# A recurrence on one core: transfers by column halves, block borders run like the inside, the broadcast of r in quarters

## The edit

Four things change in the recurrence. Each transfer of a block is divided by column halves, with a semaphore for each half: the loads become two, and the stores of half 0 wait for half 0 alone. At a border the z products, the scaling and the broadcasts of the next block's groups are placed as inside a block, that is among the steps of the block's last groups. The broadcast of r for a group and half, one matmul of 512 columns, becomes four of 128 columns, one beside each step. Each half has two PSUM banks for r in place of one, so a broadcast waits for the scaling of two groups earlier.

```diff
-        x1_in = [sem(f"x1_in{p}") for p in range(2)]
-        out_st = [sem(f"out_st{p}") for p in range(2)]
+        x1_in = [[sem(f"x1_in{p}{c}") for c in range(2)] for p in range(2)]
+        out_st = [[sem(f"out_st{p}{c}") for c in range(2)] for p in range(2)]
...
-        r_b = [bank[5], bank[6]]
+        r_b = [[bank[5], bank[6]], [bank[7], bank[0]]]
...
-        def load_x1(sp, blk, p):
-            sp.dma_start(x1_t[p][:], x1_s[bass.ds(blk, 1)].rearrange("o c s t -> (o c) s t")).then_inc(x1_in[p], 16)
+        def load_x1(sp, blk, p, c):
+            cols = slice(c * CC, (c + 1) * CC)
+            sp.dma_start(x1_t[p][:, cols, :], x1_s[bass.ds(blk, 1), :, cols].rearrange("o c s t -> (o c) s t")).then_inc(x1_in[p][c], 16)
...
                     load_r(blk, p)
-                    if stored is not None:
-                        sp.wait_ge(out_st[p], stored)
-                        settle(sp)
-                    load_x1(sp, blk, p)
+                    for c in range(2):
+                        if stored is not None:
+                            sp.wait_ge(out_st[p][c], stored)
+                            settle(sp)
+                        load_x1(sp, blk, p, c)
 
                 def store(blk, p):
+                    src = x1_t[p][:].rearrange("c (b j) t -> c b j t", j=J)
                     for c in range(2):
                         sp.wait_ge(slot_free[c], w * SWEEP + blk * NG + NG + RING)
                         settle(sp)
-                    src = x1_t[p][:].rearrange("c (b j) t -> c b j t", j=J)
-                    for b in range(B):
-                        sp.dma_start(out_v[bass.ds(blk, 1), :, b].rearrange("o c j t -> (o c) j t"), src[:, b]).then_inc(out_st[p], 16)
+                        for b in range(c * B // 2, (c + 1) * B // 2):
+                            sp.dma_start(out_v[bass.ds(blk, 1), :, b].rearrange("o c j t -> (o c) j t"), src[:, b]).then_inc(out_st[p][c], 16)
...
-                def r_piece(g, c):
+                def r_piece(g, u, c):
 
                     q, h = (p, g + skip) if g < n else (1 - p, g - n)
-                    if g in (0, n) and c == 0:
-                        pe.wait_ge(r_in[q], 48 * (loaded if q == p else loaded + 1 - p))
-                    if not isinstance(group, int) or group + g > 0:
-                        pe.wait_ge(th_ok[c], group + g)
-                    pe.matmul(r_b[c][:, 0:GS * CC], pick[:, h], r_t[q][:, :, :, c * (CC // XP):(c + 1) * (CC // XP)]
-                              .rearrange("e x u q -> e u x q"), start=True, stop=True).then_inc(r_ps[c], 1)
+                    if u == 0:
+                        if g in (0, n) and c == 0:
+                            pe.wait_ge(r_in[q], 48 * (loaded if q == p else loaded + 1 - p))
+                        if not isinstance(group, int) or group + g > 1:
+                            pe.wait_ge(th_ok[c], group + g - 1)
+                    i = pe.matmul(r_b[c][g % 2][:, u * CC:(u + 1) * CC], pick[:, h], r_t[q][:, 0, u, c * CC:(c + 1) * CC],
+                                  start=True, stop=True)
+                    if u == GS - 1:
+                        i.then_inc(r_ps[c], 1)
...
-                            if g + 1 < n:
+                            if g + 1 < n or ahead:
                                 z_piece(g + 1, u, c)
-                            if u == 1 and (g + 2 < n or ahead and g + 2 == n):
-                                r_piece(g + 2, c)
-                if ahead:
-                    for u in range(GS):
-                        for c in range(2):
-                            z_piece(n, u, c)
-                    for c in range(2):
-                        r_piece(n + 1, c)
+
+                            of, v = (g + 2, u + GS // 2) if u < GS // 2 else (g + 3, u - GS // 2)
+                            if of < n or ahead:
+                                r_piece(of, v, c)
...
                 def scale(g, c):
...
-                    if g in (0, n) and c == 0:
-                        dve.wait_ge(x1_in[q], 16 * (loaded if q == p else loaded + 1 - p))
+                    if g in (0, n):
+                        dve.wait_ge(x1_in[q][c], 16 * (loaded if q == p else loaded + 1 - p))
...
-                    if g + 2 < n or ahead and g == n - 1:
+                    if g + 2 < n or ahead:
                         for c in range(2):
-                            scale(min(g + 2, n), c)
-                if ahead:
-                    for c in range(2):
-                        scale(n + 1, c)
+                            scale(g + 2, c)
```

More of the change, by code:

```diff
@@ L67, in build @@
     assert J % SG == 0 and IPM % 4 == 0 and ST % T == 0 and SG % XP == 0 and NB % 2 == 0 and CC * GS <= 512
-    assert 3 * NG <= C and WARM % 2 == 0
+    assert 3 * NG <= C and WARM % 2 == 0 and XP == 1 and GS == 4
     assert NC > FIRST + 8 and NC % 8 == 0 and B >= 4 and B % 2 == 0
@@ L353, in scan_dma @@
                         store(2 * k + p, p)
-                        loads(2 * k + 2 + p, p, w * SWEEP + WARM + (2 * k + p + 1) * NG, (stores + k + 1) * 16 * B)
+                        loads(2 * k + 2 + p, p, w * SWEEP + WARM + (2 * k + p + 1) * NG, (stores + k + 1) * 8 * B)
                 for p in range(2):
@@ L357, in scan_dma @@
                 for p in range(2):
-                    sp.wait_ge(out_st[p], (stores + NB // 2) * 16 * B)
-                    settle(sp)
+                    for c in range(2):
+                        sp.wait_ge(out_st[p][c], (stores + NB // 2) * 8 * B)
+                        settle(sp)
         def scan_tensor(pe):
@@ L387, in block_steps @@
                         for c in range(2):
-                            r_piece(g, c)
+                            for u in range(GS):
+                                r_piece(g, u, c)
                         if g == 0:
@@ L392, in block_steps @@
                                     z_piece(0, u, c)
+                    for c in range(2):
+                        for u in range(GS // 2):
+                            r_piece(2, u, c)
                 for g in range(n):
@@ L459, in scale @@
                                       x1_t[q][:, c * CC:(c + 1) * CC, h * GS:(h + 1) * GS].rearrange("p (q x) u -> p u x q", x=XP),
-                                      r_b[c][:, 0:GS * CC].rearrange("p (u x q) -> p u x q", u=GS, x=XP),
+                                      r_b[c][g % 2][:, 0:GS * CC].rearrange("p (u x q) -> p u x q", u=GS, x=XP),
                                       ALU.mult).then_inc(th_ok[c], 1)
@@ L580, in _ @@
             sp.wait_ge(gram_ps, B * NC)
-            load_x1(sp, NB - 1, 1)
+            for c in range(2):
+                load_x1(sp, NB - 1, 1, c)
             store_r(sp, 0)
```

## The program it belongs to

```python
x = x + _L0_conv_ref(_ln_c(x), L0_conv_w_qkv, L0_conv_w_out, L0_conv_b_out, L0_conv_g)
t = _to_tokens(x)
t = t + _L0_ffn_ref(_ln_t(t), L0_ffn_W, L0_ffn_V, L0_ffn_gamma, L0_ffn_beta)

def _L0_ffn_ref(x, W, V, gamma, beta):
    Wx = jnp.einsum('bti,hi->bth', x, W)
    ...                                  # batch norm of Wx over all tokens, gamma, beta
    def step(yt, wx_t):
        yt = jax.nn.sigmoid(wx_t + yt @ V.T)
        return (yt, yt)
    _, ys = jax.lax.scan(step, y0, jnp.swapaxes(Wx, 0, 1))
    return jnp.swapaxes(ys, 0, 1)
```

## Where the time went without the edit

| what | value |
|---|---|
| time, median of 3 runs (lowest to highest) | 5048.64 us (5047.34 to 5053.07) |
| profiled execution: its time / its span | 5051.68 us / 5049.9 us |
| granted TensorE clock, mean of the span | 0.989 |
| span of the recurrence, first load of r to the end | 3830 to 5050 us |
| busy 4050 to 4070 us (inside a block): PE / DVE / ACT / POOL | 20.00 / 9.41 / 14.05 / 15.06 of 20 us |
| busy 4150 to 4170 us (a border): PE / DVE / ACT / POOL | 19.06 / 7.94 / 11.89 / 12.33 of 20 us |
| PE instructions in the same two stretches | 165 / 142 |

### One profiled run, no edit

One profiled execution on the slowest core, in us unless ns is written; L12 is line 12 of the kernel. 1 busy time (PEld: TensorE's weight loads), 2 busy tenths in 40 slices (PEclk: granted clock), 3 DMA queues, 4 the chain that ended last, 5 costly groups with the idle time before them and its releaser, 6 DMA issues. The chain is left out here.

```text
span 5049.9 us, 147380 instructions
## 1 busy us (share of the span) xinstructions
PE 4850.0 (96%) x38766; PEld 4491.2 (89%) x38766; DVE 4028.0 (80%) x13465; ACT 3900.6 (77%) x10328; POOL 3787.5 (75%) x5133
## 2 busy tenths in 40 slices
PE   7999999999999999999999999999986999999996
PEld 6799999999999999999999999899876999999996
DVE  7899999999999999999999999999964444444442
ACT  5788888888888888888888888888874666666664
POOL 6688887888887878888887888888762666666764
PEclk9999999999999999999999999999998999999998
DMA  2355555555555545555554555555475689888897
GB/s 59 94 147 149 143 146 143 145 145 146 144 147 143 148 142 146 146 142 149 143 148 141 147 144 147 143 146 149 134 199 223 167 243 262 211 240 243 248 244 158
DMA packets 1692439, 821.25 MB, mean 163 GB/s; under 512 B 1095328, under 2 KB 1623584, under 8 KB 1689936
## 3 DMA queue, kind: packets, MB, share of 16 engines
q1 hardware_dynamic: 1690528, 816.80, 57.5%
q10 hardware_dynamic: 1584, 0.79, 0.1%
HBM read 413.17 MB, written 270.01 MB: 135 GB/s over the span
## 5 line engine op out<-in xcount | busy, mean ns | idle before, releaser
L502 POOL TENSOR_TENSOR x_t<-x_t,y 128x512 f32<-128x512 f32 x512 | 769.3, 1527 | 425.4 <-ACT y L436 425.4
L436 ACT ACTIVATE y<-bank,zbias 128x128 f32<-128x128 f32 x2112 | 776.9, 368 | 387.7 <-PE bank L402 255.5
L458 DVE TENSOR_TENSOR th_t<-x_t,bank 128x512 f32<-128x512 f32 x528 | 528.6, 1042 | 645.0 <-PE bank L373 563.8
L402 PE MATMUL bank<-y,VT 128*128 128x128 f32 x4216 | 869.2, 289 | 11.0 <-issue 10.3
L380 PE MATMUL bank<-th_t,WzT 128*128 128x128 f32 x4224 | 805.2, 277 | 13.0 <-DVE th_t L458 12.8
L662 PEld LDWEIGHTS bank<-WqT,xh 128*128 128x128 f32 x4096 | 538.7, 192 | 245.3 <-issue 245.3
L402 PEld LDWEIGHTS bank<-y,VT 128*128 128x128 f32 x4216 | 671.6, 189 | 59.7 <-issue 13.2
L787 ACT ACTIVATE thT<-bank,srstd 128x128 f32<-128x128 f32 x1920 | 548.6, 369 | 191.2 <-POOL srstd L878 190.9
L805 ACT ACTIVATE onT<-bank,orstd 128x128 f32<-128x128 f32 x1920 | 548.9, 369 | 135.9 <-POOL orstd L897 135.3
L380 PEld LDWEIGHTS bank<-th_t,WzT 128*128 128x128 f32 x4224 | 635.5, 193 | 20.3 <-DVE th_t L458 20.2
L919 POOL TENSOR_TENSOR rstd<-veps,minus_half 128x4 f32<-128x4 f32 x512 | 531.4, 1038 | 76.2 <-POOL veps L915 1.2
(11 more groups left out here) (150 smaller groups left out, 11285.5 us busy)
## 6 DMA issues: line engine op xcount, KB each, us to landing
xin<-in_x SPq DMA_DIRECT2D x512, 256.0 KB, 2.9
qin<-q_image SPq DMA_DIRECT2D x512, 256.0 KB, 2.7
x2in<-in_x SPq DMA_DIRECT2D x512, 256.0 KB, 2.9
x_scratch<-x1o SPq DMA_DIRECT2D x1024, 128.0 KB, 2.1
out<-x_t SPq DMA_DIRECT2D x256, 512.0 KB, 6.6
r_t<-r_scratch SPq DMA_DIRECT2D x51, 32.0 KB, 2.1
r_scratch<-rS SPq DMA_DIRECT2D x3, 256.0 KB, 20.9
r_scratch<-rS ACTq DMA_DIRECT2D x3, 256.0 KB, 21.5
```

The lines of the kernel that those rows point to most:

```text
L402: pe.matmul(z_b[c][g % 2][:, u * CC:(u + 1) * CC], VT[:], last, start=False, stop=(u == GS - 1), skip_group_check=True).then_inc(pre_ps[c], 1)
L436: act.activation(y[c][:, g % RING, u, :], z_b[c][g % 2][:, u * CC:(u + 1) * CC], ACT.Sigmoid, bias=zbias[:]).then_inc(y_sb[c], 1)
L458: dve.tensor_tensor(th_t[c][:, g % 2].rearrange("p u (x q) -> p u x q", x=XP), x1_t[q][:, c * CC:(c + 1) * CC, h * GS:(h + 1) * GS].rearra ...
L502: pool.tensor_tensor(dst, dst, y[c][:, g % RING, :, :].rearrange("p u (x q) -> p q x u", x=XP), ALU.add).then_inc(slot_free[c], 1)
```

## On the chip

Slower: a run takes 0.91% more time than it did.

The changed kernel took 5094.4 us (median, 5092.6 to 5096.42) beside 5049.86 us for the kernel before on the same chip: 1.0091 times, with a 95% interval of 1.0077 to 1.0105. It is 45 us slower, 0.9%, and clear of the noise. The profiled execution took 5096.42 us, its span is 5094.6 us, and the first r is loaded at about 3829 us, as before; all of the loss lies in the recurrence.

The account below looks back on a forecast made before the run. It took TensorE and the transfers as nearly equal bounds, with transfers remaining at 70.1 us a block. Gains of about 1 us in 14 blocks and 5 us at both ends made 24 us, 20 counted: 5028 us, between 5006 and 5058.

Parts of the forecast that it names:

- This step: TensorE's groups: a quarter of r costs 0.055 us, so a group becomes about 4.05 us and a block 65 us.
- the way to the other side: TensorE: each quarter's 0.10 us weight load unhidden beside its 0.055 us; group 4.8 us, kernel about 5125 us; slower: chance 0.15.
- The weaker form: TensorE: only the load sets the pace, 0.10 us a quarter; a block takes about 70 us and little changes.
- the border, 4 to 5 us a block: TensorE at the change of blocks: near 4.7 us of steps without products between them, taken away by the change.
- the limit that remains: Stores, load behind them and work until the next stores: the transfers will not follow TensorE, about 70.1 us a block.
- This ring: From a block's stores through load, scaling and rest of the group to the next stores: about 70.1 us a block.
- Its 65.4 us: Transfers before the change: from the first store at 4161.59 to the scaling at 4226.94, 65.4 us.
- the halves of the load: Transfers: the first half of the load queues behind the last stores, hiding about 3 us of 23.35, an estimate.
- the forecast was 7.75 us: After the second half lands: scaling 1.05 us, some 3.3 us of the group, and 3.4 us to the next store.
- the 71.3 us a block: Recurrence before the change: 285.1 us between two scalings that lie four blocks apart, so 71.3 us a block.
- half of what the prediction counted: Recurrence: 14 blocks were to gain about 1 us each.

## Afterwards

### Why the prediction was wrong

Words used here: the V product is the f32 product of V with y in each step, the z product that of Wz with the scaled x1; a quarter is one of the four matmuls into which the broadcast of r was cut; a border is the change from one block of 64 steps to the next, and in every second block TensorE's loop returns there.

**Main cause.** The kernel became 45 us slower for two reasons of like size, both on TensorE. First, a group of four steps grew from 4.16 to 4.24 us to 4.45 us: each quarter, 0.055 us long, is followed by a V product whose first weight load it is too short to hide, and that product takes 0.28 us in place of 0.22. That is some 4 us a block, more than the border of about 3 us that the change took away (70.1 us less 16 groups), so a block without the loop's return took 71.2 us in place of 70.1. Second, a block with the return took 76.5 us in place of 71.4, so a return cost 5.3 us in place of 1.3. With r in one matmul again and all else of the change kept, 31 of the 45 us came back (1.0025 of the time before); with TensorE's loop written out and the quarters kept, 31 us too (1.0026).

**The price of a quarter.** The prediction put a quarter at 0.055 us, a fourth of a 512-column matmul, and a group at 4.05 us (its terms as written, 3.5 and 8 x 0.055, add to 3.94). This step failed. The quarter does take 0.055 us, but it costs 0.11: eight times 0.055 us a group fall on the products behind. The prediction named a hidden or unhidden weight load as the way to the other side, and priced the quarter's own load, at 0.155 us a quarter and 5125 us. It is the load of the next, f32, product that shows: four quarters in a row with four loads took 0.23 us, like one matmul of 512 columns, and only the product behind the last one was late. The weaker form that it added, 0.10 us a quarter and "little changes", had the right size for the quarter, and missed the rest. Eight z products in a row took 1.79 us, 0.224 us each, and with 0.11 us a quarter a group comes to 16 x 0.224 + 8 x 0.11 = 4.46 us; the trace shows 4.45. By the rule of the Trainium skill, "TensorE: Matmul & The Clock Gate", LDWEIGHTS, 107 ns for 128 columns, it would come to 16 x 0.224 + 8 x 0.107 = 4.44 us (an estimate).

**The border.** The prediction took the border, 4 to 5 us a block, to be gone for TensorE. That held in part, for a border of about 3 us: with the loop written out a block took 71.21 us, 16 groups of 4.45 us with no border. But once in two blocks the loop returns, and that cost more than before: 3.1 us idle on average in place of 1.7, and behind it 3.4 to 6.8 us at the lower clock after each of the six returns, where before the clock had fallen after two, for 3.4 us each. The prediction had no term for it. With the loop written out the kernel took 5064 us, 31 us less. The longer idle time goes with the place of the z products: with r in one matmul and the z products after the last step the idle time for which the profile names no wait was 10.8 us in all, with them among the steps 18.9 us. That z products queued behind the last step cover part of the idle time would explain it, but was only argued.

**The transfers.** The prediction took the transfers (a block's stores, the load behind them, and the work until the next stores) for the limit that remains, at 70.1 us a block. This ring is real, and its size was off: 72.6 us where nothing else bound (r in one matmul, loop written out), more than the 70.6 us of the kernel before, so that even without quarters and return the change lost: 1.0042 of the time before. The sum went wrong at its front. Its 65.4 us from the first store to the scaling were counted from the second store; from the first, at 4160.84, they are 66.1. And the halves of the load were to hide 3 us behind the last stores: the whole load landed 64.5 us after the first store on average, against 64.8 before, because SyncE's queue issued all stores and the loads of r first, and the load only then, as late as before: in the block whose stores began at 4161.94 it was issued at 4202.45, though the stores of its first half had landed at 4183.35. From the landing to the next stores the forecast was 7.75 us, and it took 8.1 on average, although TensorE stood without work for 2.6 to 4.2 us at each border and then ran at half its clock for 3.4 to 6.8 us, which the prediction did not count. With half of the load left out, the same kernel fell to 67.1 us a block and to 0.9894 of the time before. The base was off too: the 71.3 us a block were read from four blocks, and over 14 blocks the kernel before took 70.6 us, so that even a ring of 70.1 us would have gained about 0.5 us a block, half of what the prediction counted.

**What closed the ring.** Before, a late load delayed only the next block. With the next block's z products among the steps of the last group, TensorE, which works in order, stands at the first z product and holds up the block's own last steps, hence its last adds and its stores. In one border (r in one matmul, loop written out) the sigmoids before had ended at 4224.53, but the next V product started only at 4227.09, behind the z product that had waited for its scaling until 4226.76. With those products put back behind the last step, and r in one matmul, the kernel took 0.9954 of the time before; without that one edit it was 1.0025, so the edit gave some 34 us. So the effects do not add: undoing the quarters alone, or the loop alone, each gave 31 us, both together 23 us, because the ring then binds. The z products put back and the loop written out together were not run.

### What to carry to other kernels

Look at what a matmul hides before cutting it: here one of 0.22 us hid the next f32 product's weight load of 0.11 us, and one of 0.055 us did not, so cutting a broadcast into pieces beside each step cost on the product behind, not on the piece. Work for the next tile that depends on a transfer belongs behind the last work that the current tile's stores depend on, or an in-order engine turns two loosely coupled limits into one ring. A load cut in halves starts no earlier if both halves stand behind all stores in the queue that issues them. Read which limits lie within a few per cent of each other before moving one: here three (TensorE's groups at 71.2 us a block, the same with the loop's return at 73.5, the ring at 72.6) lay between 71 and 74 us.

### What the runs showed of the hardware

- An f32 product of 128 columns took 0.22 us behind a matmul of 0.22 us and 0.28 us behind one of 0.055 us, with its y ready. F32 weight loads followed each other at 0.11 us; bf16 matmuls of 128 columns, each with its own weight load, at 0.055 us.
- A return of TensorE's loop showed 1.4 to 3.5 us of idle time; written out, none.
- With r whole and the loop written out, TensorE stood without work for 2.6 to 4.2 us at each of 14 borders, and each time the granted clock was 0.50 afterwards, for 3.4 to 6.8 us: 0.43 us for a pair of instructions in place of 0.22. In the kernel before it stood for 1.4 to 2.1 us at six returns, and the clock fell after two. A slower TensorE that never idled inside the blocks (quarters, loop written out: 71.21 us a block, 5064 us) was faster than one that waited at each border (72.57 us, 5072 us).
